# A two-layer graph network and attention kernel: the order of VectorE's first work, and fewer identity transpositions on TensorE

## What was changed

Three lists of the fill are edited. On GpSimd, the low half of W0 goes ahead of batch 1's factors. On VectorE, the low half of the adjacency and the split of batch 0 (now high, low, high, low by chunk) go ahead of the statistics of batch 1. On TensorE, the second and third group of identity transpositions go from 10 to 9 and from 10 to 6, and the five behind the first product are gone.

```diff
@@ GpSimd, fill
                 power(b, 0, h0_f)
                 scaled(b, 0)
+                w0_low_part()
                 shifted(c, 0)
                 power(c, 0, h0_f)
                 scaled(c, 0)
-                w0_low_part()
                 pool.wait_ge(b0_in, 16)
                 add_b0(b)
@@ VectorE, fill
                 shifted(b, 0)
+                adj_low_part()
+                high_first(0)
+                low_first(0)
+                high_first(1)
+                low_first(1)
                 stats_x(c)
                 gather(c, 0)
-                adj_low_part()
-                high_first(0)
-                high_first(1)
-                low_first(0)
-                low_first(1)
                 stats_x(d)
@@ TensorE, fill
                 transpose_adj()
-                warm(10)
+                warm(9)
                 pe.wait_ge(nb_done[0], 1)
-                warm(10)
+                warm(6)
                 wait(pe, adjt_ready, 1)
                 aggregate(b, d_ps[0])
-                warm(5)
                 wait(pe, w0_ready, 1)
                 graph_product(b, d_ps[1])
```

## The program it belongs to

```python
h = jnp.maximum(_layernorm(x), 0.0)
x = x + (adj @ h) @ W0 + b0                       # graph layer
h = jnp.maximum(_layernorm(x), 0.0)
q, k, v = h @ Wq + bq, h @ Wk + bk, h @ Wv + bv   # 8 heads of 32
scores = q @ k.T / sqrt(32) + (1 - adj) * -1e9
x = x + (softmax(scores) @ v) @ Wo + bo
```

## The kernel as it stood

| what | before |
|---|---|
| time, median of 3 (lowest to highest) | 557.57 us (556.77 to 558.07) |
| profiled execution: its time, its span | 557.44 us, 555.6 us |
| TensorE matmul / weight load busy | 545.5 us (98%) / 505.7 us |
| VectorE / ScalarE / GpSimd busy | 489.1 / 488.0 / 397.3 us |
| mean granted TensorE clock | 0.998 |
| chain that ended last | PE 93%, ACT 2%, DVE 2%, issue 1%, DMA 1% |

### Profiler output for the unedited kernel

One profiled execution on the slowest core, in us unless ns is written; L12 is line 12 of the kernel. 1 busy time (PEld: TensorE's weight loads), 2 busy tenths in 40 slices (PEclk: granted clock), 3 DMA queues, 4 the chain that ended last, 5 costly groups with the idle time before them and its releaser, 6 DMA issues.

```text
span 555.6 us, 17368 instructions
## 1 busy us (share of the span) xinstructions
PE 545.5 (98%) x5084; PEld 505.7 (91%) x5084; DVE 489.1 (88%) x1981; ACT 488.0 (88%) x1546; POOL 397.3 (71%) x510
## 2 busy tenths in 40 slices
PE   7899999999999999999999999999999999999997
PEld 6888999999999999999999999999999999999985
DVE  4788988889888889888889888889888889888997
ACT  4689989889898889899989899889889889898994
POOL 5876777787787787787777787777777787775410
PEclk9999999999999999999999999999999999999999
DMA  6188668667667766768766668765768666667771
GB/s 196 42 182 194 146 157 189 140 153 169 152 153 175 161 150 151 170 151 189 153 161 146 157 150 186 174 144 139 163 150 181 151 162 151 154 139 173 152 181 69
DMA packets 53117, 86.87 MB, mean 156 GB/s; under 512 B 10272, under 2 KB 12064, under 8 KB 53024
## 3 DMA queue, kind: packets, MB, share of 16 engines
q1 hardware_dynamic: 53024, 85.76, 67.2%
HBM read 10.23 MB, written 8.39 MB: 34 GB/s over the span
## 4 chain that ended last, share of the span: by engine, by line
PE 93%; ACT 2%; DVE 2%; issue 1%; DMA 1%; POOL 0%; SPq 0%; DVEq 0%; POOLq 0%
PE d_ps L1169 47%; PE pt_ps L1235 20%; PE s_ps L1223 12%; PE o_ps L1254 10%; PE d_ps L1195 2%; DMA xt<-in_x_dram 1%; ACT probs L998 1%; PE d_ps L1242 1%; ACT h L949 0%; PE s_ps L1298 0%; DVE st L564 0%; PE o_ps L1169 0%; PE s_ps L1169 0%; DVE x L586 0%; ACT probs_t L1008 0%
## 5 line engine op out<-in xcount | busy, mean ns | idle before, releaser
L998 ACT ACTIVATE probs<-s_ps,nmax 128x256 f32<-128x256 f32 x512 | 237.8, 483 | 8.2 <-DVE nmax L610 4.6
L610 DVE CUSTOM_DVE_ANT_0 s_ps<-s_ps,far 128x256 f32<-128x256 f32 x512 | 205.5, 447 | 33.6 <-PE s_ps L1223 32.2
L1235 PE MATMUL pt_ps<-ident,probs 128*128 128x128 f32 x1024 | 148.5, 273 | 0.4 <-ACT probs_t L1008 0.3
L1008 ACT ACTIVATE probs_t<-pt_ps 128x512 f32<-128x512 f32 x160 | 98.1, 615 | 26.0 <-PE pt_ps L1235 25.1
L1235 PEld LDWEIGHTS pt_ps<-ident,probs 128*128 128x128 f32 x1024 | 117.1, 140 | 2.3 <-ACT probs L998 1.2
L1223 PE MATMUL s_ps<-qk_st 128*128 128x256 f32 x512 | 113.9, 306 | 0.0
L998 ACT ACTIVATION_READ_ACCUMULATOR probs<-s_ps,nmax 128x1 f32 x512 | 110.4, 216 | 0.0
L319 POOL TENSOR_TENSOR attn_s<-attn,attn_s 128x512 fp32r<-128x512 f32 x31 | 43.4, 1398 | 65.0 <-DVE attn_s L535 65.0
L1223 PEld LDWEIGHTS s_ps<-qk_st 128*128 128x128 f32 x512 | 78.0, 191 | 12.2 <-issue 11.1
L319 POOL TENSOR_TENSOR qk_s<-qk_f,qk_s 128x512 fp32r<-128x512 f32 x60 | 77.6, 1294 | 14.6 <-DVE qk_s L547 14.6
L610 DVE DVE_READ_ACCUMULATOR2_ANT nmax<- 128x1 f32 x512 | 71.2, 139 | 0.0
(11 more groups left out here) (126 smaller groups left out, 1021.9 us busy)
## 6 DMA issues: line engine op xcount, KB each, us to landing
qk_st<-qk_s SPq DMA_DIRECT2D x512, 128.0 KB, 2.5
xt<-in_x_dram SPq DMA_DIRECT2D x32, 256.0 KB, 3.2
out_dram<-x SPq DMA_DIRECT2D x31, 256.0 KB, 2.9
adj_nat<-in_adj_dram SPq DMA_DIRECT2D x1, 256.0 KB, 2.9
w_in<-in_L_gnn_weight_dram SPq DMA_DIRECT2D x1, 256.0 KB, 5.1
w_in<-in_L_gnn_Wk_dram SPq DMA_DIRECT2D x1, 256.0 KB, 6.8
w_in<-in_L_gnn_Wq_dram SPq DMA_DIRECT2D x1, 256.0 KB, 7.0
w_in<-in_L_gnn_Wv_dram SPq DMA_DIRECT2D x1, 256.0 KB, 7.2
```

The lines of the kernel that those rows point to most:

```text
L610: last = nc.vector.tensor_tensor_reduce(bank[:, c, :], bank[:, c, :], far[:, c, :], 1.0, BIG, ALU.add, ALU.min, nmax[:, b.slot(2), h, c:c ...
L998: last = nc.scalar.activation(probs[:, h % 4, c, :], s_ps[h % S_BANKS][:, c, :], ACT.Exp, bias=nmax[:, b.slot(2), h, c:c + 1], scale=-1.0, ...
L1008: nc.scalar.activation(probs_t[:, b.slot(2), h, :, :], pt_ps[h % 2][:, :, :], ACT.Copy).then_inc(pt_out[h % 2], 1)
L1235: last = nc.tensor.transpose(pt_ps[h % 2][:, d, P * c:P * (c + 1)], probs[:, h % 4, c, P * d:P * (d + 1)], ident[:, :])
```

## Timing with the edit

Run time stayed within half a per cent, up by 0.19%.

| | before | after |
|---|---|---|
| median of 22 runs (lowest to highest) | 556.91 us (556.26 to 558.07) | 557.98 us (557.63 to 559.24) |
| ratio, 95% interval | | 1.0019 [1.0013, 1.0026] |
| profiled execution: its time, its span | 557.44 us, 555.6 us | 557.96 us, 556.1 us |
| instructions in the trace | 17,368 | 17,348 |

The kernel became slower by about 1.1 us where 1.0 us of gain was forecast, and its median lies above the forecast range (555.7 to 557.7). The two profiled executions lie only 0.52 us apart, and their traces 0.5 us: the profiled execution of the kernel before lies 0.5 us above that kernel's median.

What follows compares the result with a forecast made beforehand. Engines waiting on each other bound the first 15 us, TensorE all behind about 40 us. The first product's 1.2 us gain, about 1.05 kept, carried as 1.0: 557.6 - 1.0 = 556.6 us, range 555.7 to 557.7.

Steps and rivals of the forecast that it cites:

- The five identity transpositions behind the first product fill idle time and delay nothing.: TensorE behind the first product: removing the five costs nothing; TensorE then stands idle about 1.4 us.
- Time won in the fill is therefore kept to the end only if all engines move together, and the rest of the kernel can neither give more nor hide it.: Whole kernel: engines wait on each other in the first 15 us, TensorE limits behind about 40 us; 1.0 us carried.
- The first product 1.2 us earlier.: Fill, batch 0: adjacency and split ahead of batch 1's statistics; operands ready at 8.1, product at 8.25 instead of 9.45.
- about 7.9: GpSimd in the fill: forecast start of w0's low half, 1.28 us long, ahead of batch 1's factors.
- the forecast 8.25: TensorE in the fill: forecast start of the first product, 1.2 us earlier than before.
- Batch 1's normalisation at 10.9, against 11.65.: Fill, batch 1: factors at 10.8 behind later statistics and w0's low half, so normalisation starts 0.75 us earlier.
- But the longer chain, through the first graph product, its residual and batch 0's second statistics, should keep about 1.05 us.: Fill, batch 0's chain: keeps about 1.05 us of the first product's 1.2 us; 1.0 us carried to the end.
- The rival, a fall of the clock (559 us).: TensorE's idle gap halves the granted clock, two or three products take twice 1.67 us; about 559 us; slower: 0.11.

## Afterwards

### Why the prediction was wrong

**The main cause.** The change takes ten identity transpositions out of TensorE's list, and that alone makes the kernel slower: with nothing else changed it took 558.09 us against 557.10 for the kernel before, measured beside it, ratio 1.0017 [1.0002, 1.0032], where the whole change measured 1.0019 [1.0013, 1.0026]. The ten cost no time where they stood: the first graph product follows the first product after 3.17 us with them and 3.16 without. But in the traces the shorter list moves a 16 KB load of instructions from 37.5 to 43.3 us (39 to 43 us in every kernel with the shorter list). There the SP queue is issuing sixteen transfers back to back, one each 0.64 us, and one of them is held up: gaps of 0.99 us after the change, and of 1.55 to 2.07 us in the five other kernels with the short list. Batch 5's x is issued behind them, VectorE starts its statistics late (51.50 us instead of 51.05), and through GpSimd TensorE is late with it (query products at 55.63 instead of 55.19). With the list at its old length the load comes at 36 to 38 us, while the queue waits anyway.

Three pairs of kernels carry this. In all of them GpSimd's subtraction for w0 no longer held up VectorE's split.

- Short list: TensorE led by 0.72 us at 52 us and was 0.48 behind at 69 us, 558.16 us. With the transpositions of before put back, measured beside it: 0.86 us ahead at 69 us, 556.54 us. (This second kernel had no wait on GpSimd; VectorE was ahead in its trace by 0.07 us, which is luck.)
- With ten transpositions added, but five of them at another place than before: lead of 0.69 us kept, 556.81 us (557.29 for the kernel before beside it). So it is their number and not their place.
- With the short list, but batch 5's x issued before the sixteen transfers: one issue still held for 1.55 us, lead of 0.77 us kept, 556.66 us, against 558.09 for the thinned kernel beside it.

Each kernel has one trace. That the load on queue 8 holds the issue is read from their times and not from a run that moves the load alone: in all six traces in which it fell among the sixteen issues, the gap began within 0.4 us of its start and ended 0.31 to 0.44 us behind its end.

**"The five identity transpositions behind the first product fill idle time and delay nothing."** True of the engine's time, and the step that failed: the sum counted instructions only by how long they run. It had no term for their place in the list, by which their number also sets when the next block of instructions is fetched, and that cost the lead and more: 1.20 us between 52 and 69 us with the collision out of the way, 1.60 us with the transpositions thinned alone.

**"Time won in the fill is therefore kept to the end only if all engines move together, and the rest of the kernel can neither give more nor hide it."** The first half was right, and the DMA queue was left out of "all engines". It runs from 37 to 48 us without a pause, so whatever holds one issue moves the x behind it. In the kernel before, VectorE already waited 0.65 us for batch 5's x. TensorE did not stand, but nothing was left over either: GpSimd's low half of h1t ended at 55.05 and the products that read it started at 55.19, and as little, 0.15 us, lay between them after the change (55.48 and 55.63). So a later x had to reach TensorE. That the rest gives nothing more and hides nothing held from 69 us on, where the difference stays within 0.46 to 0.53 us to the end; between 52 and 69 us it took something away, which the prediction did not have.

**The first product 1.2 us earlier.** It came 0.16 us earlier (9.29 against 9.45). Two things were wrong with the term.

- GpSimd's subtraction for w0 was put at "about 7.9", on top of VectorE's split, and was charged only to GpSimd. Both read two tensors in SBUF. It started at 7.59, VectorE's last low part at 7.64, and that took 1.50 us instead of 0.42. Where VectorE was ahead, by 0.07 us, its part took 0.42 and GpSimd's 1.50 instead of 1.26; with GpSimd made to wait, VectorE's took 0.43. The Trainium skill, "SBUF — State Buffer", section "Who interferes with whom", says that a VectorE instruction with two SBUF inputs contends with a GpSimd instruction that reads SBUF, and that the order of issue decides which of them is blocked. Both orders of this case agree: the later one grew, by 1.08 us and by 0.24. With VectorE ahead the product came at 8.24 to 8.41, close to the forecast 8.25; with GpSimd ahead 1.08 us has to be added, which gives 9.3.
- The 9.45 us of before rested on one landing: VectorE had waited 1.72 us for batch 1's x, until 6.48. In two other traces with that order x was there at 5.80 and 5.35, and in the latter the product started at 8.36 without any reordering on VectorE. So the new order is worth 1.2 us only when x lands late, and about 0.1 us when it lands as early as that.

**Batch 1's normalisation at 10.9, against 11.65.** It came at 11.79, since its statistics moved with the blocked part. With the block removed it came at 10.92, so this term was right.

**"But the longer chain, through the first graph product, its residual and batch 0's second statistics, should keep about 1.05 us."** It did not, even with the block removed. The first product and the first graph product were then both 1.21 us earlier, batch 1's normalisation 0.73, and TensorE at 52 us 0.72. In eight of the nine traces beside that of the kernel before, TensorE's shift at 52 us equals that of batch 1's normalisation within 0.05 us; the ninth has w0's low half in its old place and a second collision. So these traces say that batch 1 sets the pace of the fill, though no run changed its chain alone, and the forecast of 1.0 us would have been about 0.3 us too high without any loss behind it.

**The rival, a fall of the clock (559 us).** It named the right part of the change for a wrong reason: the granted clock was 1.00 from 10 to 12 us after the change, and the twelve matmuls of the first product took 1.67 us as before.

**What stays open.** Why the load on queue 8 comes 2 to 6 us later than in the kernel before when the list is ten transpositions shorter, more than these run for (0.14 to 0.18 us each), was not found. Whether the load holds the SP queue at the DMA engines or in the issuing hardware was not tried. And of the 1.1 us between the medians the two traces show 0.5: the profiled execution of before (557.44 us) was 0.5 us slower than its median, which a late x at 6.48 would explain, but no second trace of that kernel was taken.

### What to carry to other kernels

Instructions that fill waits still have a length in the program: adding or removing some can shift the engine's later instruction loads (here ten fewer moved one from 37.5 to 43.3 us), and where another queue issues a long burst with something urgent behind it, that can cost a microsecond. Issue loads that a chain will need before long bursts of other issues, not behind them; here, with that one move beside the wait on GpSimd, the instruction load still fell into the burst and cost nothing (556.66 us, all 12 runs within 0.3 us). And before work of two SBUF operands is moved on GpSimd, look at what VectorE does at that time: a 0.42 us subtraction became 1.50 us because of 0.05 us of order. A row that rests on a DMA wait is a sample, not a base: the same x let VectorE start at 5.35, 5.80 and 6.48 us in three traces. And before a gain is carried to the end, ask which batch sets the pace: with 1.21 us won on batch 0's first product TensorE was later 0.72 us ahead, no more than batch 1's normalisation had won.

### What was not expected of the hardware

- A single 16 KB instruction load goes with a pause of the DMA issue queue of another engine: gaps of 0.99 to 2.07 us where 0.64 is the rule, in each of the six traces in which one fell between 39 and 44 us, and no such gap in that burst in the four in which it fell between 36 and 38. The next issue follows 0.31 to 0.44 us behind the end of the load. The Trainium skill, "Runtime: NRT & Kernel Launch", section "Instruction fetch mechanics", calls the cost of such a load mostly hidden. For the engine that loads this case agrees: TensorE's only wait between 39 and 44 us was 0.35 us with a load at 40.27 and 0.34 us in the kernel before, without one. For the queue beside it, it does not.
- VectorE's and GpSimd's block is decided by tens of nanoseconds: 0.05 us one way and 0.07 us the other, between two kernels that do not differ on either engine.
